# A fourth unit of a scan's sums moved from VectorE to TensorE in every second slot

## The diff under test

The table of how many units TensorE sums has an entry for each slot instead of one for each chunk. In the even slots of chunks 1 and 2 (16, 18, ..., 46) it is 4 instead of 3: the two adds of unit 3 leave VectorE, and TensorE's program gets that unit's two matmuls between the first and second quarter of the output projection. GpSimd's refill of unit 3 for the next slot then waits for TensorE's sum. All other slots keep their split; the products with C are not moved. The rest of the diff is the new indexing.

```diff
-PE_U = (2, 3, 3, 8)
-DV_U = (2, 2, 2, 4)
+PE_C = (2, 3, 3, 8)
+DV_C = (2, 2, 2, 4)
+PE_U = tuple(PE_C[gs // MT] + (MT <= gs < 3 * MT and gs % 2 == 0) for gs in range(XT))
+DV_U = tuple(DV_C[gs // MT] for gs in range(XT))
...
 def before(table, gs):
-    return MT * sum(table[:gs // MT]) + gs % MT * table[gs // MT]
+    return sum(table[:gs])
...
 def adds(gs, q):
     c = gs // MT
-    return [(u, n) for u in range(PE_U[c], NU) for n in range(U) if u + (2 if u < POOL_U[c] else 1) == q]
+    return [(u, n) for u in range(PE_U[gs], NU) for n in range(U) if u + (2 if u < POOL_U[gs] else 1) == q]
...
                     if t >= OLAG and j == 0:
                         quarter(no, 0)
+                        sums(gs, 3)
                         quarter(no, 1)
...
                 if gs > 0:
-                    c = (gs - 1) // MT
-                    if q < PE_U[c]:
+                    if q < PE_U[gs - 1]:
                         pool.wait_ge(pe_y, n_sum(gs - 1, q))
```

More of the change, by code:

```diff
@@ L48 @@
 TAIL = LAG + XT
-PE_U = (2, 3, 3, 8)
-DV_U = (2, 2, 2, 4)
+PE_C = (2, 3, 3, 8)
+DV_C = (2, 2, 2, 4)
+PE_U = tuple(PE_C[gs // MT] + (MT <= gs < 3 * MT and gs % 2 == 0) for gs in range(XT))
+DV_U = tuple(DV_C[gs // MT] for gs in range(XT))
 ADD_U = tuple(NU - u for u in PE_U)
 POOL_U = tuple(NU - u for u in DV_U)
-SAVE_U = tuple(u if c % HALVES < HALVES - 1 else 0 for c, u in enumerate(POOL_U))
-KEEP_U = tuple(u if c % HALVES < HALVES - 1 else 0 for c, u in enumerate(DV_U))
+CARRY = tuple(gs // MT % HALVES < HALVES - 1 for gs in range(XT))
+SAVE_U = tuple(u * f for u, f in zip(POOL_U, CARRY))
+KEEP_U = tuple(u * f for u, f in zip(DV_U, CARRY))
 def before(table, gs):
-    return MT * sum(table[:gs // MT]) + gs % MT * table[gs // MT]
+    return sum(table[:gs])
 def n_sum(gs, q):
@@ L69, in n_add @@
 def n_add(gs, q, n):
-    return U * (before(ADD_U, gs) + q - PE_U[gs // MT]) + n + 1
+    return U * (before(ADD_U, gs) + q - PE_U[gs]) + n + 1
 def n_mult(gs, q, n):
-    return U * (before(DV_U, gs) + q - POOL_U[gs // MT]) + n + 1
+    return U * (before(DV_U, gs) + q - POOL_U[gs]) + n + 1
 def n_pool(gs, q):
@@ L85, in n_keep @@
 def n_keep(gs, q):
-    return before(KEEP_U, gs) + q - POOL_U[gs // MT] + 1
+    return before(KEEP_U, gs) + q - POOL_U[gs] + 1
 def n_scan(gs, n):
@@ L457, in _ @@
                         last = UPB * (n + 1) - 1
-                        if last < POOL_U[c - 1]:
+                        if last < POOL_U[gs]:
                             sp.wait_ge(pool_c, n_pool(gs, last))
                         else:
-                            sp.wait_ge(pool_c, n_pool(gs, POOL_U[c - 1] - 1))
+                            sp.wait_ge(pool_c, n_pool(gs, POOL_U[gs] - 1))
                             sp.wait_ge(dve_m, n_mult(gs, last, U - 1))
@@ L674, in sums @@
                 c = gs // MT
-                if not 0 <= gs < XT or q >= PE_U[c]:
+                if not 0 <= gs < XT or q >= PE_U[gs]:
                     return
-                if q < POOL_U[c]:
+                if q < POOL_U[gs]:
                     pe.wait_ge(pool_c, n_pool(gs, q))
@@ L685, in sums @@
                 for n in range(U):
-                    ins = mm(p_y, idt[:], hb[:, q, n, :], start=(q == 0 and n == 0), stop=(q == PE_U[c] - 1 and n == U - 1))
+                    ins = mm(p_y, idt[:], hb[:, q, n, :], start=(q == 0 and n == 0), stop=(q == PE_U[gs] - 1 and n == U - 1))
                 ins.then_inc(pe_y, 1)
@@ L973, in exps @@
                 for n in range(U):
-                    if pg >= 0 and pq < POOL_U[pg // MT]:
+                    if pg >= 0 and pq < POOL_U[pg]:
                         act.wait_ge(dve_sc, n_scan(pg, pq * U + n))
@@ L982, in save @@
                 c, m = gs // MT, gs % MT
-                if SAVE_U[c] == 0 or q >= POOL_U[c]:
+                if SAVE_U[gs] == 0 or q >= POOL_U[gs]:
                     return
@@ L1213, in scan @@
                     init = states[:, m, k:k + 1]
-                    if n == 0 and q < POOL_U[c - 1]:
+                    if n == 0 and q < POOL_U[gs - MT]:
                         dve.wait_ge(act_h, n_save(gs - MT, q))
@@ L1217, in scan @@
                         dve.wait_ge(dve_h, n_keep(gs - MT, q))
-                to = hb[:, q, n, :] if q < POOL_U[c] else da[:, n, :]
+                to = hb[:, q, n, :] if q < POOL_U[gs] else da[:, n, :]
                 v.tensor_tensor_scan(to, da[:, n, :], hb[:, q, n, :], init, ALU.mult, ALU.add).then_inc(dve_sc, 1)
@@ L1222, in keep @@
                 c, m = gs // MT, gs % MT
-                if KEEP_U[c] == 0 or q < POOL_U[c]:
+                if KEEP_U[gs] == 0 or q < POOL_U[gs]:
                     return
@@ L1239, in add @@
                 c = gs // MT
-                if n == 0 and u < POOL_U[c]:
+                if n == 0 and u < POOL_U[gs]:
                     dve.wait_ge(pool_c, n_pool(gs, u))
-                elif u >= POOL_U[c]:
+                elif u >= POOL_U[gs]:
                     dve.wait_ge(dve_m, n_mult(gs, u, n))
-                if u == PE_U[c] and n == 0:
-                    dve.wait_ge(pe_y, n_sum(gs, PE_U[c] - 1))
+                if u == PE_U[gs] and n == 0:
+                    dve.wait_ge(pe_y, n_sum(gs, PE_U[gs] - 1))
                 else:
@@ L1251, in direct @@
                 c = gs // MT
-                if ADD_U[c] > 0:
+                if ADD_U[gs] > 0:
                     dve.wait_ge(dve_a, n_add(gs, NU - 1, U - 1))
@@ L1368, in times_c @@
                 c = gs // MT
-                if q >= POOL_U[c]:
+                if q >= POOL_U[gs]:
                     return
@@ L1372, in times_c @@
                     pool.wait_ge(ld_c[q // UPB], 16 * (c + 1))
-                if SAVE_U[c] > 0:
+                if SAVE_U[gs] > 0:
                     pool.wait_ge(act_h, n_save(gs, q))
```

## The program it belongs to

```python
xn = _layernorm(x)                                  # x: (2, 1024, 1024)
proj = xn @ W_in.T; x, gate = proj[..., :2048], proj[..., 2048:]
x = silu(causal_conv4(x) + conv_b)
ts, Bm, Cm = rms_forward of the three parts of x @ W_x.T      # 64, 16, 16 wide
dt = softplus(ts @ W_dt.T + b_dt)
def step(state, inp):
    dt_t, B_t, C_t, u_t = inp
    dA = jnp.exp(dt_t[..., None] * A)
    state = state * dA + (dt_t * u_t)[..., None] * B_t[:, None, :]
    y = jnp.einsum('bdn,bn->bd', state, C_t)
    return (state, y)
s = ((ys + x * D) * silu(gate)) @ W_out.T
g = silu(H + delta)                                 # feed-forward of xn
out = x + s * g
```

## The kernel as it stood

| | before |
|---|---|
| time, median of 3 (lowest, highest) | 2396.47 us (2391.56, 2397.45) |
| profiled execution: time, span | 2394.66 us, 2392.6 us |
| granted TensorE clock, mean | 0.982 |
| busy share of the span: PE, DVE, POOL, ACT | 93%, 88%, 84%, 54% |
| busy in 800 to 1800 us of the span: PE, DVE, POOL, ACT | 948.81, 963.47, 961.44, 579.87 us |
| sums with the identity, L686 | 1024 records, mean 611 ns |
| adds on VectorE, L1248 | 512, mean 680 ns |

### Profiler output for the unedited kernel

How to read it: one execution, slowest core, us unless ns; L and a number is a source line. 1 busy time by engine, 2 the same in 40 slices (tenths; PEclk the granted TensorE clock), 3 DMA queues, 4 the chain that set the end, 5 groups by cost and what they waited for, 6 DMA issues and landing times.

```text
span 2392.6 us, 19758 instructions
## 1 busy us (share of the span) xinstructions
PE 2230.6 (93%) x5404; PEld 983.5 (41%) x5404; DVE 2097.2 (88%) x2547; ACT 1296.9 (54%) x2306; POOL 2004.6 (84%) x870
## 2 busy tenths in 40 slices
PE   8999999999999899999999899999997699898999
PEld 5553444444443344444443344444443233333344
DVE  4424899999998999999999999999999999999971
ACT  5655466556655655566556655565556444444520
POOL 0004799999998999999999999999999999999960
PEclk9999999999999999999999999999998799999999
DMA  4436233323336633333337532333224522222234
GB/s 163 161 122 245 71 112 106 102 77 112 97 105 227 228 121 105 120 121 128 102 106 253 217 128 104 122 120 120 100 81 165 200 73 67 67 66 74 76 129 155
DMA packets 142973, 301.85 MB, mean 126 GB/s; under 512 B 14288, under 2 KB 45264, under 8 KB 138768
## 3 DMA queue, kind: packets, MB, share of 16 engines
q1 hardware_dynamic: 142864, 300.59, 37.0%
HBM read 228.97 MB, written 71.43 MB: 126 GB/s over the span
## 4 chain that ended last, share of the span: by engine, by line
DVE 34%; PE 21%; POOL 20%; issue 12%; ACT 11%; DMA 1%; DVEq 0%; SPq 0%; ACTq 0%; POOLq 0%
POOL hb L1365 13%; DVE hb L1219 11%; DVE da L1219 10%; POOL hb L1377 7%; PE ps L586 6%; DVE ps L1248 6%; ACT da L979 5%; PE ps L686 4%; DVE hb L1236 3%; PE da L586 2%; PE ps L727 2%; PE ps L667 2%; DVE xc L1188 1%; PE ps L548 1%; PE da L727 1%
## 5 line engine op out<-in xcount | busy, mean ns | idle before, releaser
L1365 POOL TENSOR_TENSOR hb<-dtu,bb 128x1024 f32<-128x1024 f32 x512 | 1194.7, 2361 | 37.3 <-DVE dtu L1204 37.3
L979 ACT ACTIVATE da<-ndt,aex 128x512 f32<-128x512 f32 x1024 | 682.4, 686 | 864.0 <-DVE hb L1236 604.1
L1377 POOL TENSOR_TENSOR hb<-hb,cb 128x1024 f32<-128x1024 f32 x352 | 829.9, 2361 | 97.7 <-ACT states L986 73.8
L686 PE MATMUL ps<-hb,idt 128*128 128x512 f32 x1024 | 486.5, 611 | 73.8 <-DVE hb L1236 37.4
L1219 DVE TENSOR_TENSOR_SCAN hb<-da,hb 128x512 f32<-128x512 f32 x384 | 454.4, 1210 | 28.0 <-ACT da L979 23.4
L1219 DVE TENSOR_TENSOR_SCAN hb<-da,states,hb 128x512 f32<-128x512 f32 x320 | 392.3, 1268 | 15.2 <-ACT da L979 14.4
L727 PE MATMUL ps<-yb,wo 128*128 128x512 f32 x858 | 382.8, 596 | 12.9 <-DVE xo L1273 12.9
L1248 DVE TENSOR_TENSOR ps<-ps,hb 128x512 f32<-128x512 f32 x512 | 348.1, 680 | 38.0 <-PE ps L686 28.9
L586 PE MATMUL ps<-xn,wg 128*128 128x512 f32 x768 | 342.4, 595 | 6.9 <-ACT fo L910 6.9
L586 PE MATMUL ps<-xn,wx 128*128 128x512 f32 x768 | 337.7, 592 | 0.0
L686 PEld LDWEIGHTS ps<-hb,idt 128*128 128x128 f32 x1024 | 189.8, 192 | 349.3 <-issue 202.2
(11 more groups left out here) (138 smaller groups left out, 1745.3 us busy)
## 6 DMA issues: line engine op xcount, KB each, us to landing
wx<-w_in SPq DMA_DIRECT2D x64, 512.0 KB, 4.1
wo<-w_o SPq DMA_DIRECT2D x58, 512.0 KB, 3.6
wg<-w_g SPq DMA_DIRECT2D x48, 512.0 KB, 3.6
u_d<-uo SPq DMA_DIRECT2D x64, 256.0 KB, 2.0
ui<-u_d SPq DMA_DIRECT2D x64, 256.0 KB, 3.2
bb<-bc_d SPq DMA_DIRECT2D x16, 1024.0 KB, 8.3
cb<-bc_d SPq DMA_DIRECT2D x16, 1024.0 KB, 6.3
sgi<-sg_d SPq DMA_DIRECT2D x64, 256.0 KB, 3.6
```

The source lines that it names most:

```text
L686: ins = mm(p_y, idt[:], hb[:, q, n, :], start=(q == 0 and n == 0), stop=(q == PE_U[c] - 1 and n == U - 1))
L979: f(da[:, n, :], ndt[:, gs % 2, :], ACT.Exp, scale=aex[:, gs % 2, k:k + 1]).then_inc(act_da, 1)
L1365: nc.gpsimd.tensor_tensor(hb[:, q], w, bb[:, q * U:(q + 1) * U, :], ALU.mult).then_inc(pool_b, 1)
L1377: nc.gpsimd.tensor_tensor(hb[:, q], hb[:, q], cb[:, q * U:(q + 1) * U, :], ALU.mult).then_inc(pool_c, 1)
```

## Forecast, written ahead of the run

VectorE was taken to bound all sixteen changed slots: 16 x 1.18 = 18.9 us saved, less about 2 us for other waits, gives 17 us gained, 2379.5 us, between 2373 and 2392 us.

## Timing with the edit

Faster: a run takes 0.54% less time than it did.

| | before | after |
|---|---|---|
| time, median (lowest, highest) | 2396.14 us (2391.56, 2398.59), 6 runs | 2382.78 us (2379.11, 2386.84), 6 runs |
| profiled execution: span | 2392.6 us | 2380.9 us |
| granted TensorE clock, mean | 0.982 | 0.984 |

The ratio after to before is 0.9946, 95% interval 0.9933 to 0.9959: 13.4 us faster, where 17 us were forecast.

The account below looks back on a forecast made before the run.

Parts of the forecast that it names:

- the prediction's sum: Slots 16 to 46 even: VectorE gives up 1.18 us in each of 16 slots, 18.9 us in all.
- the 2 us taken off for both: All changed slots: about 2 us deducted from the gain for slots in which another wait takes over.
- Adds in chunk 1: VectorE, changed slots: next scan starts 0.59 us after an add, so two removed adds give 1.18 us a slot.
- the prediction's strongest counter-case: Every changed slot: late sum of unit 3 delays VectorE's add of unit 4; 28 us lost, 2424 us; slower had 0.06.
- Adds in chunk 2: VectorE, changed slots of chunk 2: the same 1.18 us a slot claimed, from rows of chunk 1.
- what each engine needs for a pair: Pair of slots: GpSimd needs 65.1 us, under the 66.1 us that VectorE would then need.
- The matmuls: counted as absorbed: TensorE, changed slots: four added records cost 1.74 us, taken in by its 1.80 us wait for uo in the next slot.

## Afterwards

### Why the prediction was right, and for half the wrong reason

The time lies in the range and the direction held: 13.4 us were gained (ratio 0.9946), 17 us were forecast. The prediction held VectorE for the limit in all sixteen changed slots, took 1.18 us off each for the two adds that leave it, and let the matmuls that TensorE gets vanish in its idle time. The main cause of the outcome is two effects of about 6 us each, and only the first was foreseen. In the profiled runs chunk 1 gives 6.06 us by the adds that left VectorE; chunk 2 gives 5.81 us because the added matmuls keep TensorE's granted clock from falling. By the prediction's sum each chunk would have given 9.4 us, less the 2 us taken off for both, so that the total came near is in part luck: a gain in chunk 2 that wasn't foreseen stands in for one that didn't come.

**Adds in chunk 1: right.** The step that the next scan starts 0.59 us after an add, and that two adds gone are 1.18 us a slot, is what the trace after shows: between two starts of VectorE's dt\*u operation, the interval that held the removed adds went from 33.06 to 31.86 us, and a pair of slots from 67.30 to 66.2 us. One pair of the seven from dt\*u 17 to 31 (numbered by the slot that it is for) came out 0.5 us longer than before, 67.81 us, where VectorE's add of unit 4 waited 1.34 us for the new sum:

```profile
872.97 0.70 DVE L1253 TENSOR_TENSOR ps<-ps,hb 128x512 f32<-128x512 f32 x1 [1.34 <-PE ps L690]
```

That is the prediction's strongest counter-case, that the new sum comes late and the matmuls land on the path; it turned up in slot 18 and, with a wait of 2.06 us, in slot 34, not in every slot. The eighth changed slot of chunk 1, 30, gave nothing: the interval that held its removed adds, from dt\*u 31 to 32, is 45.21 us before and after. Six gains of about 1.1 us less 0.5 us make the 6 us.

**Adds in chunk 2: wrong.** This is the step that failed. The sum multiplied 1.18 us by 16 slots, from rows of chunk 1 alone. Chunk 2 starts its scans from zero, where chunk 1 takes saved states, and a scan row is 1.21 us there against 1.28 us, so VectorE has less to do. GpSimd waits there for ScalarE to save the states, where in chunk 1 it waits for the scan itself. No run separates what these two differences do, but the traces show their outcome: a pair is paced by a loop across engines. In the trace after, GpSimd runs 13 operations without a gap from 1663.36 us, and the next sum starts behind them at 1693.50 us (30.14 us); then TensorE goes from the sum of unit 0 to that of unit 2, which VectorE's add waits for (1693.50 to 1703.32, 9.82 us); and VectorE and ScalarE go from such an add up to the save of the even slot's third unit, which GpSimd waits for (26.80 us from 1636.56 to 1663.36, one pair earlier). 30.14 + 9.82 + 26.80 is 66.76 us, the pair. The removed adds come while GpSimd runs; in their place VectorE now waits 1.21 us for GpSimd. The chain of waits of the kernel after shows the passage:

```profile
1663.11 0.18 ACT states L991
1663.29 0.07 issue
1663.36 2.35 POOL hb L1381
...
1679.58 11.57 POOL hb L1369 x5
1691.15 2.31 POOL hb L1381
1693.46 0.04 issue
1693.50 1.98 PE ps L690 x4
1695.49 3.43 PE ps L671 x8
```

The prediction compared what each engine needs for a pair (65.1 us on GpSimd, 66.1 us on VectorE) and took the largest. No single engine needs 66.75 us (busy in such a pair: TensorE 64.9, GpSimd 64.9, VectorE 63.4 us); the loop does. Two matmuls put into it, in the odd slots of chunk 2, made the pair 68.46 us and the kernel 11.6 us slower than the kernel after, though TensorE had stood idle 1.2 and 0.6 us in each pair. And with the change made in chunk 2 alone (2389.42 us against 2395.37 us before), chunk 2 took as long as with the matmuls added and no add removed: 401.5 us from dt\*u 34 to 46 in both, against 406.0 us before.

**The matmuls: counted as absorbed, in fact a gain.** The prediction had them fill idle time and end there. With the two matmuls added in each of the sixteen slots and no add removed, the kernel took 2391.10 us against 2395.37 us before. In the kernel before, TensorE waits 2.3 us in the odd slots of chunk 2 ahead of the sum of unit 0, and in four of five such cases the clock falls to 0.50 just before or during the sum; that sum lies on the loop, and VectorE's add behind it waits 1.9 to 2.1 us for it instead of 0.4 us, so a fall costs the kernel about 1.7 us, 68.4 us instead of 66.7 us a pair. With the matmuls in the even slot TensorE waits 1.0 to 1.3 us there (once 1.5), and the clock stays at 1.00.

**Neither half is worth much without the other in chunk 1.** With the adds dropped and no matmul added (unit 3 summed nowhere) the kernel took 2393.76 us, ratio 0.9992, not told from no change: TensorE then waits 2.3 us in chunk 1 as well, the clock falls there four times, and pairs of 66.19 us turn into pairs of 67.87 us. From dt\*u 17 to 31 the adds gone give 0.9 us, the matmuls alone 0.2 us, both together 6.1 us. The gain of 6 us in chunk 1 exists because the work was moved to TensorE and not just taken away from VectorE.

The slots of chunk 3 are unchanged. The profiled run after took 2.0 us more than the one before from dt\*u 47 on; the clock falls there in each run at other places, which may be the reason, but no run tests it.

### What to carry to other kernels

Where three engines are each about 95% busy, compare more than their sums: follow the waits once around a period, in every stage that the change touches, and ask whether the moved work lies on that loop. Work that lies on it makes the period longer even where its engine has idle time, as two matmuls in the odd slots did here; and on TensorE filling idle time can be a gain of its own, as two unused matmuls a pair showed. Read the granted clock of each stretch before pricing a change on either side.

### What the runs showed of the hardware

Waits of little over 2 us went with falls of TensorE's clock in a stream that is busy otherwise. The slots of chunks 1 and 2 of the six profiled kernels hold 192 sums of unit 0. Ahead of 18 of them TensorE waited 2.22 to 2.55 us; at 13 of these the clock fell to 0.50 for a time and the sum's four records took 2.4 to 3.6 us. Ahead of the other 174 it waited at most 1.79 us, and the four records never took over 2.0 us. Why five of the 18 kept the clock is open. One of them, of the kernel before,

```profile
1637.12 1.99 PE L686 MATMUL ps<-hb,idt 128*128 128x512 f32 x4 [2.30 <-POOL hb L1377]
```

has the same wait as its neighbours with a fall, and the longest of the five was 2.48 us, so the length of the wait alone doesn't decide. The Trainium skill, TensorE: Matmul & The Clock Gate, "What's actually happening", says that "the default state is throttled, and activity releases the throttle". Two kernels agree with the direction, one that differs from before only in TensorE's matmuls and one only in VectorE's adds: with matmuls added there is no fall in chunk 2 from its first pair on, and with adds dropped there are four falls more in chunk 1 and one more in chunk 2.
